# A second buffer for the layer 1 projection weights, and the layer 0 bias rows in reused memory

## What was changed

The buffer for the weights of layer 1 is doubled, with a semaphore for each half. Sets 0 and 1 are loaded at the start; behind the last product of set j the queue loads set j + 2, not j + 1, at the same place in the list. `vb_rows`, the bias rows that layer 0 alone reads, is taken from memory that layer 1 uses again.

```diff
-        w1_sb = sb("w1_sb", [P, CB, 3, P])
+        w1_sb = sb("w1_sb", [P, 2, CB, 3, P])
...
-        vb_rows = sb("vb_rows", [P, C])
...
             u = sb0("u", [P, CB, L])
+            vb_rows = sb0("vb_rows", [P, C])
...
-        w1_in, wproj_in, out_sent = sem("w1_in"), sem("wproj_in"), sem("out_sent")
+        w1_in = [sem(f"w1_in{i}") for i in range(2)]
+        wproj_in, out_sent = sem("wproj_in"), sem("out_sent")
...
-            sp.dma_start(w1_sb[:], w1[0]).then_inc(w1_in, 16)
+            for j in range(2):
+                sp.dma_start(w1_sb[:, j], w1[j]).then_inc(w1_in[j], 16)
...
-                if step[0] == "P1" and step[2:] == (2, 1) and step[1] + 1 < SETS:
+                if step[0] == "P1" and step[2:] == (2, 1) and step[1] + 2 < SETS:
 
                     sp.wait_ge(product, products(step))
-                    sp.dma_start(w1_sb[:], w1[step[1] + 1]).then_inc(w1_in, 16)
+                    sp.dma_start(w1_sb[:, step[1] % 2], w1[step[1] + 2]).then_inc(w1_in[step[1] % 2], 16)
...
                     if h == 0:
-                        pe.wait_ge(w1_in, 16 * (j + 1))
+                        pe.wait_ge(w1_in[j % 2], 16 * (j // 2 + 1))
...
-                        last = mm(b[:], w1_sb[:, k, t, :], x1[:, k, h * HALF:(h + 1) * HALF],
+                        last = mm(b[:], w1_sb[:, j % 2, k, t, :], x1[:, k, h * HALF:(h + 1) * HALF],
```

## The computation

```python
def _L0_conv_ref(...):            # layer 0: softmax attention, 8 heads
    u = normalised x
    qkv = einsum('oc,nchw->nohw', qkv_w, u) + qkv_b
    ...                           # softmax over 1024 positions for each head
    return x + einsum('oc,nchw->nohw', out_w, y) + out_b

def _L1_conv_ref(x, w_qkv, w_dw, w_pw, w_proj):
    qkv = _conv(x, w_qkv)                                  # the projection P1
    agg = _conv(_conv(qkv, w_dw, groups=..., pad=2), w_pw, groups=192)
    qkv = concatenate([qkv, agg], axis=1)
    q, k = relu(...), relu(...)                            # groups of 8 channels
    vk = einsum('bhdn,bhen->bhde', v, k)                   # v has a row of ones more
    out = einsum('bhde,bhen->bhdn', vk, q)
    out = out[:, :, :-1] / (out[:, :, -1:] + EPS)
    return x + _conv(out, w_proj)
```

## Baseline

| what | before |
|---|---|
| time, median of 3 | 587.61 us |
| the profiled execution | 588.11 us, span 586.3 us |
| spans of the cores | 577.2 to 586.3 us |
| TensorE busy | 538.2 us (92%) |
| VectorE busy | 361.4 us (62%) |
| ScalarE busy | 213.0 us (36%) |
| idle before the P1 matmuls (L595) | 22.1 us, of it 21.6 us until the weights had come |
| granted clock, mean | 0.976 |

### Its profile

One profiled execution on the slowest core, in us unless ns is written; L12 is line 12 of the kernel. 1 busy time (PEld: TensorE's weight loads), 2 busy tenths in 40 slices (PEclk: granted clock), 3 DMA queues, 4 the chain that ended last, 5 costly groups with the idle time before them and its releaser, 6 DMA issues.

```text
span 586.3 us, 7793 instructions; the slowest of 8 cores (577.2 to 586.3 us)
## 1 busy us (share of the span) xinstructions
PE 538.2 (92%) x3140; PEld 331.0 (56%) x3140; DVE 361.4 (62%) x498; ACT 213.0 (36%) x371; POOL 34.7 (6%) x39
## 2 busy tenths in 40 slices
PE   0899999999999999999999929972999999999996
PEld 0344566666666666876554416441656666465652
DVE  4442677667766776775322467982602389989766
ACT  0310555555555555755220511330133612311200
POOL 0457200100000003000000000000000000000000
PEclk9999999999999999999999959995999999999999
DMA  8694600100000000000004352677577562673005
GB/s 245 168 325 181 188 1 1 37 1 1 0 1 2 2 0 1 1 1 1 1 1 81 90 145 57 170 193 194 122 163 190 162 171 52 154 197 86 0 1 143
DMA packets 39251, 51.75 MB, mean 88 GB/s; under 512 B 18224, under 2 KB 33072, under 8 KB 38832
## 3 DMA queue, kind: packets, MB, share of 16 engines
q1 hardware_dynamic: 38064, 49.16, 31.8%
q10 hardware_dynamic: 1152, 2.10, 1.3%
HBM read 37.02 MB, written 14.22 MB: 87 GB/s over the span
## 4 chain that ended last, share of the span: by engine, by line
PE 82%; DMA 8%; SPq 4%; DVE 3%; issue 1%; ACT 1%; POOL 0%; DVEq 0%
PE bank L595 11%; PE bank L567 10%; PE bank L546 10%; PE scores L691 10%; PE bank L665 9%; PE bank L556 8%; PE scores L707 6%; PE bank L584 5%; PE bank L537 5%; SPq L494 3%; DMA w_sb<-in_w 3%; DMA image<-img 3%; PE bank L634 2%; PE bank L647 2%; DMA u<-in_x 1%; PE bank L653 1%
## 5 line engine op out<-in xcount | busy, mean ns | idle before, releaser
L595 PE MATMUL bank<-x,w_sb 128*128 128x512 f32 x192 | 90.8, 623 | 22.1 <-DMA w_sb<-in_w 21.6
L982 DVE TENSOR_REDUCE neg_max<-scores 128x1 f32<-128x1024 f32 x64 | 78.2, 1224 | 42.4 <-PE scores L691 40.8
L715 ACT ACTIVATE probs<-scores,neg_max 128x1024 f32<-128x1024 f32 x64 | 71.4, 1116 | 38.6 <-DVE neg_max L982 36.7
L691 PE MATMUL scores<-k_st,q_st 128*128 128x512 f32 x256 | 80.1, 435 | 0.6 <-ACT probs L715 0.6
L595 PEld LDWEIGHTS bank<-x,w_sb 128*128 128x128 f32 x192 | 37.2, 200 | 65.0 <-issue 64.5
L1042 DVE SCALAR_TENSOR_TENSOR acc<-pad,dw_kv_sb,acc 128x1024 f32<-128x1024 f32 x48 | 61.3, 1277 | 18.6 <-ACT acc L715 18.6
L556 PE MATMUL bank<-ident,probs 128*128 128x128 f32 x512 | 66.3, 272 | 0.5 <-DVE k_st L967 0.5
L556 PEld LDWEIGHTS bank<-ident,probs 128*128 128x128 f32 x512 | 59.3, 141 | 7.6 <-DVE k_st L967 0.7
L546 PE MATMUL bank<-u,wqk_sb 128*128 128x512 f32 x128 | 59.3, 612 | 3.3 <-ACT u L715 3.3
L567 PE MATMUL bank<-pt,vy 128*64 128x256 f32 x512 | 58.8, 382 | 0.6 <-DVE pt L987 0.6
L665 PE MATMUL bank<-feat,wproj_sb 128*128 128x512 f32 x128 | 58.5, 593 | 0.0
(11 more groups left out here) (80 smaller groups left out, 474.2 us busy)
## 6 DMA issues: line engine op xcount, KB each, us to landing
im<-image SPq DMA_DIRECT2D x96, 161.0 KB, 5.1
image<-img SPq DMA_DIRECT2D x8, 648.0 KB, 4.5
fused<-made_w SPq DMA_DIRECT2D x8, 576.0 KB, 3.6
wc<-fused SPq DMA_DIRECT2D x24, 192.0 KB, 4.4
w_sb<-in_w SPq DMA_DIRECT2D x4, 768.0 KB, 8.2
u<-in_x SPq DMA_DIRECT2D x4, 512.0 KB, 6.2
wqk_sb<-in_w0qk SPq DMA_DIRECT2D x4, 512.0 KB, 9.2
x<-in_x SPq DMA_DIRECT2D x1, 2048.0 KB, 10.9
```

The lines of the kernel that those rows point to most:

```text
L595: last = mm(b[:], w1_sb[:, k, t, :], x1[:, k, h * HALF:(h + 1) * HALF], start=(k == 0), stop=(k == CB - 1))
L691: last = mm(scores[hd][:, h * HALF:(h + 1) * HALF], q_st[:, j % 2, hd, qb * P:(qb + 1) * P], k_st[:, j % 2, hd, part, h * HALF:(h + 1) * H ...
L715: return nc.scalar.activation(dst, src, func, **kw)
L982: v.tensor_reduce(neg_max[:, n % 4:n % 4 + 1], scores[n % 2][:], AX_X, ALU.max, negate=True)\
```

## Forecast, written ahead of the run

TensorE was taken to bound layer 1: 26.8 us removed there, but VectorE's idle times can give only 23.7; less about 2, 22 us off 587.6, so 565.5 us predicted, range 561 to 572 us.

## Measured

The kernel now needs 4.2% less time.

The changed kernel takes 0.9576 of the time of the kernel before (95% interval 0.9516 to 0.9637): 563.9 and 562.66 us in two of its six executions, against a median of 587.77 us before. A second series, on a chip on which the kernel before takes 595.51 us, gave 572.38 us and a ratio of 0.9607 (0.9578 to 0.9636).

What follows compares the result with a forecast made beforehand.

Steps and rivals of the forecast that it cites:

- The main cause: Layer 1 on TensorE, 337 to 408 us: two waits for projection weights, 10.36 and 11.23 us, vanish with two buffers.
- VectorE takes a part back: Behind the first pause: VectorE works through its taps until 346.2 us, so TensorE waits 1 to 2 us for `num_t`.
- the bound: VectorE's idle times in the two pauses, 9.66 and 14.07 us, together 23.7 us, are what its fixed order can give.
- New waits for the images: Behind the second pause: image 3's reads, closely following the image write, no longer hide; 1 to 3 us of new waits.
- The slow matmuls behind a pause: Eight matmuls after each pause take 6.26 and 6.09 us, against 3.60 at full clock; removing this gives about 2 x 2.6 us.

## Review

### Why the prediction was right, and which of its steps were not

The prediction was 565.5 us, 22 us less than before. The measured ratio of 0.9576 makes 24.9 us of 587.77; the ratio of the second series, 0.9607 on another chip, makes 23.1 us.

**The main cause.** TensorE stood still twice for weights that were loaded into the buffer it had just used. With the second buffer filled a set ahead, the 21.3 us of such waits on one core are zero. That the early load is the cause, and not the changed memory layout, is shown: with two buffers and the moved bias rows, but each set loaded as late as before, the kernel took 0.9992 of the time before (0.9968 to 1.0016), and the waits were back at 19.8 to 23.0 us on the eight cores. With only the first of the two loads early it took 0.9756 (0.9734 to 0.9777), so each pause is a cost of its own.

**The sum on one core.** On core 1 the span fell from 585.2 to 560.6 us, and layer 1, counted from the same group of matmuls at 321 us, by 25.5 us. The rows give: 21.3 us of waits for weights, 5.3 us because the two groups behind the pauses take 3.60 us, not 5.93 and 6.59, and 1.3 us of waits for image reads; against it 1.8 us of new waits for `num_t` (results of VectorE that TensorE takes between the pauses) and 1.4 us of slower matmuls behind them. That is 24.7 us. I had named neither the 1.3 us nor the 1.4 us; that they nearly cancel is luck.

**VectorE takes a part back: right, slightly mis-sized.** I said that VectorE's idle time in the two pauses, 9.66 and 14.07 us, is what its fixed order can give, and that TensorE would wait 1 to 2 us for `num_t` behind the first. The waits are 1.50 and 0.32 us, and with the slower matmuls behind them TensorE loses 3.2 us. VectorE's idle time between 331 and 412 us fell to 0.2 us, so it did become as tight as TensorE there. But the bound left out a third wait of VectorE, for TensorE's projection product, between the pauses: 2.54 us on core 0, where the prediction was read, 1.6 on core 1. With it VectorE could give 25.3 us on core 1, not 23.7, and layer 1 became 25.5 us shorter there.

**New waits for the images: this step failed.** I expected 1 to 3 us, since the reads of image 3 no longer hide under the second pause. In the changed kernel no core waits for them, though the reads now follow the image write as soon as it has landed (8.4 us behind it on core 1, 17.1 before). I had also overlooked that the kernel before already waits for image reads, 0.2 to 2.1 us on six of its eight cores, at the second image, between the pauses, and that this wait would go. It goes because TensorE comes later: from the same projection group to the second image's matmuls it needs 19.5 to 21.2 us, where the kernel before needs 17.5 to 17.7, held up by the wait for `num_t`; the reads themselves are issued no earlier or later behind that group (on core 1 11.1 and 11.2 us). When VectorE's steps were put three taps earlier, so that TensorE hardly waited for `num_t`, it needed 17.5 us again, and a wait of 0.4 to 2.4 us was back at the second image on every core; on four cores the waits that I expected behind the second pause appeared too, 0.3 to 3.0 us. The time ratio of that kernel was 0.9578 (0.9558 to 0.9597), no better than without. So in this stretch three chains, TensorE, VectorE and the queue of image transfers, now end within about 2 us of each other (an estimate: TensorE came up to 3.7 us sooner, and waited for up to 2.4 of it).

**The slow matmuls behind a pause: the cause and the size were right.** I added 2.6 us for each pause. That the idle engine is the reason is shown by late loads with 12 extra matmuls in each pause: the eight behind took 3.60 to 3.75 us wherever TensorE had been idle for at most 1.3 us, also where the weights had only just landed, and 5.40 us in the one place where it had been idle for 2.28 us. Their cost is seen in the time with 24 extra matmuls in each pause: these put 41.2 us of work in the place of 21.3 us of waits, 19.9 us more, and the mean core span rose by 14.9 us only, from 585.9 us with late loads to 600.7; the difference, 5.0 us, is the two groups at 3.60 us. With 12, run on the other chip, no gain showed (1.0005, 0.9984 to 1.0026). The granted clock was lower there outside the pauses, 0.91 between 354 and 398 us and 0.97 behind, but that chip gave the kernel before a lower clock too (0.963 in the mean, against 0.977), so whether filling a pause lowers the clock elsewhere stays open. The two series of the changed kernel don't settle it either: 4.2% at a mean clock of 0.995 and more, 3.9% at 0.970 to 0.981, on two chips and with overlapping intervals.

The Trainium skill's page "TensorE: Matmul & The Clock Gate", section "Part 1: The HAM clock gate", says that the array runs at 1.2 GHz by default and that activity releases 2.4 GHz. The kernel before agrees: the same eight matmuls took 3.60 us elsewhere and 5.2 to 6.8 us behind the pauses of its eight cores, and while they ran on core 0 the granted clock read 0.58 and 0.60, most of that time at 1.2 GHz.

### What to carry to other kernels

A wait for a reload into a single buffer is worth its own length and the slow matmuls behind it, less what the next engine in line can't follow: add up every idle time of that engine over the whole stretch, those between the pauses too. When several chains end close together, taking the last wait from one of them gives it to the next, as with VectorE and the images here; look at all the waits again before such a repair, those that a delay elsewhere has hidden too. The same kernel had a mean clock of 0.977 on one chip and 0.963 on another, so compare the granted clock of each stretch with that of the old kernel on the same chip before a change is credited with a gain or blamed for a loss.

### What the runs showed of the hardware

Keeping TensorE busy does not keep it at full clock. On the second chip the same eight matmuls took 3.60 us in some places and 4.38 us in others, with no wait in the 9 us ahead; here TensorE's timeline on core 3 of the changed kernel in its second series:

```profile
361.47 7.03 PE L597 MATMUL bank<-x,w_sb 128*128 128x512 f32 x16
...
370.08 4.38 PE L597 MATMUL bank<-x,w_sb 128*128 128x512 f32 x8
374.39 6.51 PE L709 MATMUL scores<-im,wc 96*32 96x256 f32 x96
...
387.69 3.60 PE L597 MATMUL bank<-x,w_sb 128*128 128x512 f32 x8
```

3.60 to 4.38 us is a factor of 0.82 and, for the image matmuls, 5.39 to 6.51 us one of 0.83; the granted clock of the window from 370 to 386 us reads 0.82, and over the first group of extra matmuls in the kernel with 12 of them in each pause it read 0.81. It lasted from 370 to about 385 us here. In front of it TensorE had been busy without a pause since 360 us, and DMA moved 206 GB/s in the window from 356 to 395 us.

The Trainium skill's page "TensorE: Matmul & The Clock Gate", section "Part 1: The HAM clock gate", names a peak-current limiter that takes a whole die to 13/16 of the clock, 0.8125, when three or more of its cores do dense matmuls. The level agrees with the 0.81 of the window. The page has it held while the load lasts; in these runs it came and went while all eight cores were busy. Nor was it always the whole die: in the profiled execution of the changed kernel cores 4 and 5 read 0.81 from 340 to 500 us, and cores 6 and 7 of the same die 1.00 and 0.99. What sets its beginning and end was not tried.

The second chip was also slower with the kernel before, 595.51 against 590.82 and 587.77 us, so only ratios are compared between the two.
